# The first four steps of a software-pipelined four-layer kernel: load order, bias adds, stencil rows and weight splits

### What does this kernel compute?

```python
# layer 0: expert MLP, residual, layer norm
h = gelu(x @ Wi[e] + bi[e]); r = h @ Wo[e] + bo[e] + x
f = norm(r) * gamma[e] + beta[e]
# layer 1: stencil on the 256 x 256 grid, one Euler step
df = -(grad(A0*f, rows) + grad(A1*f, cols)) + 0.5 * (
    grad2(B0*f, rows) + grad2(B1*f, cols) + grad(grad(B2*f, cols), rows) + grad(grad(B2*f, rows), cols))
x2 = max(f + df * dt, 0)
# layer 2: one of three MLPs by c (c == 2 has three products, the others two), residual, norm
x3 = norm(x2 + mlp[c](x2)) * gamma2 + beta2
# layer 3: down, gelu, adapter of the domain, up, residual, norm
out = norm(x3 + up(adapter[d](gelu(down(x3))))) * gamma3 + beta3
```

### Which lines change?

In the first steps only: the expert index is worked out first and the loads start once it is there; the first item's input weights come in four chunks with a semaphore each (the layout in memory now has the chunk outside); the small constants come from SyncE's queue in steps 1 and 2, after the item's loads, and no longer from ScalarE's queue at the start. VectorE adds the output bias for items 0 and 1, from a third row loaded with gamma and beta. For items 0 and 1 the row products of the stencil take six matmuls with the rows unexchanged, and no copies and exchange. Layer 2's weights are loaded early in step 2, split by ScalarE at the end of step 2, and all low parts are made by VectorE in step 3. VectorE's order in steps 0 to 3 is new.

```diff
@@ sync @@
-            sp.wait_ge(index_step, INDEX_STEPS)
+            sp.wait_ge(index_step, EXPERT_STEP)
...
                     if is_step(j, odd, 0):
-                        sp.dma_start(wo_sb[0][:, BI:], wo[...][:, BI:]).then_inc(wi_ahead, 16)
-                        sp.dma_start(wi_sb[:, :, :I0 // 2], wi_e[:, :, :I0 // 2]).then_inc(wi_ahead, 16)
-                        sp.dma_start(wi_sb[:, :, I0 // 2:], wi_e[:, :, I0 // 2:]).then_inc(wi_loaded, 16)
+                        for c in range(CHUNKS):
+                            sp.dma_start(wi_sb[:, c], wi_e[:, c]).then_inc(first_wi[c], 16)
+                            if c == 0:
+                                sp.dma_start(wo_sb[0][:, BI:], wo[...][:, BI:]).then_inc(first_bi, 16)
...
-                    if is_step(j, odd, 0):
-                        load_x(at)
                     if is_step(j, odd, 1):
                         sp.dma_start(grid_sb[:], grids).then_inc(grids_loaded, 16)
+                    if is_step(j, odd, 2):
+                        layer2_raw_loads()
...
-                    if not is_step(j, odd, 0):
-                        load_x(at)
+                    load_x(at)
+                    if is_step(j, odd, 0):
+                        sp.wait_ge(index_step, INDEX_STEPS)
+                    if is_step(j, odd, 1):
+                        sp.dma_start(dt_sb[:], dt.partition_broadcast(P)).then_inc(dt_loaded, 16)
+                        sp.dma_start(ends_sb[:], ends).then_inc(consts_loaded, 16)
+                        sp.dma_start(const_sb[:], consts).then_inc(consts_loaded, 16)
+                    if is_step(j, odd, 2):
+                        layer23_loads()
+                        sp.dma_start(cols2_sb[:], cols2).then_inc(rows_loaded, 16)
+                        sp.dma_start(rows_sb[:], rows.partition_broadcast(P)).then_inc(rows_loaded, 16)
...
-                if is_step(j, odd, 2):
-                    layer23_loads()
@@ gpsimd @@
             def add_layer0_bias(at):
-                if not at.on:
+                if not at.on or isinstance(at.n, int) and at.n < 2:
                     return
...
-                if is_step(j, odd, 3):
-                    split_layer2()
@@ scalar @@
-            act.dma_start(const_sb[:], consts).then_inc(consts_loaded, 16)
-            act.dma_start(ends_sb[:], ends).then_inc(consts_loaded, 16)
-            act.dma_start(rows_sb[:], rows.partition_broadcast(P)).then_inc(rows_loaded, 16)
-            act.dma_start(dt_sb[:], dt.partition_broadcast(P)).then_inc(rows_loaded, 16)
-            act.dma_start(cols2_sb[:], cols2).then_inc(rows_loaded, 16)
...
-                if is_step(j, odd, 3):
-                    split_layer2(slice(1))
                 gelu_h(l0, range(4, IT))
                 x2_high(l2)
-                if is_step(j, odd, 3):
-                    split_layer2(slice(1, None))
...
                 split(new, range(CHUNKS // 2, CHUNKS))
+                if is_step(j, odd, 2):
+                    split_layer2()
@@ vector @@
+            def split_layer2(first, last):
+
+                for n, (buf, block, size) in enumerate(w2_raw[first:last], first):
+                    dve.wait_ge(w2_split_act, n + 1)
                     nc.vector.tensor_tensor(w2_lo[:, block:block + size, :], buf[:],
                                             w2_hi[:, block:block + size, :].bitcast(F32), ALU.subtract
                                             ).then_inc(w2_split_step, 1)
...
+            def add_first_bias(at):
+
+                dve.wait_ge(x_loaded[at.buf], 32)
+                nc.vector.tensor_tensor(x_sb[at.buf][:], x_sb[at.buf][:],
+                                        rows0_sb[at.buf][:, 2].unsqueeze(1).to_broadcast([P, ST, H]), ALU.add
+                                        ).then_inc(first_bias, 1)
...
+                first = isinstance(j, int) and 2 * j + odd < 4
+                if first:
+                    if l0.on and not ln0.on:
+                        add_first_bias(l0)
+                        split(new, range(CHUNKS))
+                        grid_factors()
+                        halved_sums()
+                    if ln0.on:
+                        scaled0(ln0)
+                        if l2.on:
+                            split_layer2(0, W2_FIRST)
+                            x2_low(l2)
+                            split_layer2(W2_FIRST, len(w2_raw))
+                        stencil_rows(ln0)
+                        if l0.n == 1:
+                            add_first_bias(l0)
+                    if ln0.on or not l0.on:
+                        split(new, range(CHUNKS))
+                    if l2.on:
+                        hidden_low(l2)
+                    if l0.on:
+                        layer0_statistics(l0)
+                    if ln0.on:
+                        stencil_columns(ln0)
+                    if l0.on:
+                        centred0(l0)
+                    if l2.on:
+                        add_layer2_beta()
+                    return
@@ tensor @@
             def rows_of_stencil(at):
 
-                pe.wait_ge(edges_swapped, 32 * (at.n + 1))
+                if is_unexchanged(at):
+                    pe.wait_ge(prep_step, PREP_STEPS * at.n + PREP_ROWS)
+                    wait(pe, final_step, at.n)
+                    for m, parts in enumerate((((TP0, p_plus, 0), (TM0_OWN, p_minus, 0), (TP_CORNER, p_plus, 1)),
+                                               ((TM_CORNER, p_minus, 0), (TP1_OWN, p_plus, 1), (TM1, p_minus, 1)))):
+                        for n, (matrix, operand, half) in enumerate(parts):
+                            mm = nc.tensor.matmul(l1_ps[:, m, :], const_sb[:, matrix], operand[:, half, :],
+                                                  start=(n == 0), stop=(n == 2))
+                    mm.then_inc(l1_mm, 1)
+                    return
...
                 first_l2 = isinstance(l2.n, int) and l2.n == 0
+                if is_step(j, odd, 2):
+                    pe.wait_ge(consts_loaded, 32)
+                    rows_of_stencil(ln0)
                 if first_l2:
                     project(l0, 1)
                     pe.wait_ge(w2_loaded, 32)
-                    pe.wait_ge(w2_split_step, len(w2_raw))
+                    pe.wait_ge(w2_split_step, W2_FIRST)
...
+                if first_l2:
+                    pe.wait_ge(w2_split_step, len(w2_raw))
                 if l2.on:
                     layer2_out(l2, c)
```

More of the change, by code:

```diff
@@ L67 @@
 EXPERT, MLP, ADAPTER, DOMAIN = (k * B for k in range(4))
-TP0, TP1, TM0, TM1, IDENT = range(5)
+TP0, TP1, TM0, TM1, IDENT, TP1_OWN, TM0_OWN, TP_CORNER, TM_CORNER = range(9)
+EXCHANGED = 2
 LN_STEPS, LN_RESID, LN_STATS = {0: 9, 2: 7, 3: 2}, 1, {0: 5, 2: 5, 3: 1}
@@ L113, in sem @@
             return ctx.enter_context(nc.semaphore(name))
-        const_sb = sb("const_sb", [P, 5, P])
+        const_sb = sb("const_sb", [P, 9, P])
         ends_sb = sb("ends_sb", [P, 2, 2, 4])
@@ L141, in program @@
         two = range(2)
-        wi_sb = sb("wi_sb", [P, KT, I0])
+        wi_sb = sb("wi_sb", [P, CHUNKS, KT, CHUNK])
         xT_sb = sb("xT_sb", [P, KT, S])
-        wi_hi, wi_lo = sb("wi_hi", [P, KT, I0], F32R), sb("wi_lo", [P, KT, I0], F32R)
+        wi_hi, wi_lo = (sb(name, [P, CHUNKS, KT, CHUNK], F32R) for name in ("wi_hi", "wi_lo"))
         xT_hi, xT_lo = sb("xT_hi", [P, KT, S], F32R), sb("xT_lo", [P, KT, S], F32R)
@@ L147, in program @@
         x_sb = [sb(f"x_sb{i}", [P, ST, H]) for i in two]
-        rows0_sb = [sb(f"rows0_sb{i}", [P, 2, H]) for i in two]
+        rows0_sb = [sb(f"rows0_sb{i}", [P, 3, H]) for i in two]
         b2b_sb = [sb(f"b2b_sb{i}", [P, 2]) for i in two]
@@ L181, in program @@
         shift3 = sb("shift3", [P, 1])
[L184 to L189, removed]
+        w2_raw = [(hA, W1_NR, NA), (x3[0], W1_TSR, ST), (y[0], W1_SR, ST), (y[1], W1_SR + ST, ST),
+                  (x3[1], W2_TSR, ST), (r[3], W3_SR, ST)]
+        assert sum(size for _, _, size in w2_raw) == L2_BLOCKS
+        W2_FIRST = 4
         h_ps = ps("h_ps", [P, 4, S])
@@ L204, in program @@
         w2_raw_loaded, wi_loaded = sem("w2_raw_loaded"), sem("wi_loaded")
-        wi_ahead = sem("wi_ahead")
+        first_xT, first_bi, first_wi = sem("first_xT"), sem("first_bi"), [sem(f"first_wi{c}") for c in range(CHUNKS)]
+        dt_loaded = sem("dt_loaded")
         wo_loaded = [sem(f"wo_loaded{i}") for i in two]
@@ L221, in program @@
         edges_act, edges_swapped = sem("edges_act"), sem("edges_swapped")
+        first_bias = sem("first_bias")
         x_bias_added, x2_bias_added, y_beta_added = (
@@ L255, in is_step, with is_unexchanged @@
             return isinstance(j, int) and 2 * j + odd == t
+        def is_unexchanged(at):
+            return isinstance(at.n, int) and at.n < EXCHANGED
         def is_last(at):
@@ L306, in load_x @@
                              ).then_inc(x_loaded[at.buf], 16)
-                sp.dma_start(rows0_sb[at.buf][:],
```

(74 more changed lines are left out.)

43 lines of the change are left out of this document (16 added, 27 removed).

### What did one profiled run look like?

How to read it: one execution, slowest core, us unless ns; L and a number is a source line. 1 busy time by engine, 2 the same in 40 slices (tenths; PEclk the granted TensorE clock), 3 DMA queues, 4 the chain that set the end, 5 groups by cost and what they waited for, 6 DMA issues and landing times.

```text
span 399.8 us, 9006 instructions
## 1 busy us (share of the span) xinstructions
PE 370.1 (93%) x2342; PEld 324.8 (81%) x2343; DVE 334.5 (84%) x752; ACT 247.4 (62%) x601; POOL 132.8 (33%) x224
## 2 busy tenths in 40 slices
PE   7898995999999899999999999999999999987871
PEld 5886875989898798989898988888898989876750
DVE  1369999999769999999995999999995977987474
ACT  1545291757649494949495585858592855646552
POOL 0101161314325261616160434343330613443441
PEclk9898998999999999999999999999999999999997
DMA  7996890919139492939492585859490943212413
GB/s 216 334 375 230 272 331 7 322 30 324 27 98 273 142 271 81 294 97 293 104 291 71 193 208 184 216 173 228 169 232 0 297 104 61 56 33 54 88 28 105
DMA packets 31694, 69.07 MB, mean 173 GB/s; under 512 B 9266, under 2 KB 11826, under 8 KB 27570
## 3 DMA queue, kind: packets, MB, share of 16 engines
q1 hardware_dynamic: 24178, 55.39, 39.8%
q0 software_dynamic: 6768, 12.32, 18.6%
q10 hardware_dynamic: 720, 1.00, 0.7%
HBM read 64.48 MB, written 4.19 MB: 172 GB/s over the span
## 4 chain that ended last, share of the span: by engine, by line
PE 44%; DVE 22%; issue 13%; ACT 5%; POOL 2%; DMA 1%; DVEq 1%; ACTq 0%; SPq 0%; POOLq 0%
PE o_ps L1055 12%; PE h_ps L1027 11%; PE l2o_ps L1027 6%; PE l2h_ps L1027 4%; DVE wi_lo L863 3%; PE l2h_ps L1105 3%; DVE r L778 2%; PE pair_ps L1069 2%; PE l_ps L1165 2%; DVE stats L784 2%; PE l_ps L1166 2%; DVE f L829 1%; ACT r L549 1%; PE pair_ps L1142 1%; DMA p_plus<-edges 1%
## 5 line engine op out<-in xcount | busy, mean ns | idle before, releaser
L1055 PE MATMUL o_ps<-wo_sb,hT 128*128 128x256 f32 x512 | 118.3, 386 | 2.3 <-ACT hT L580 2.3
L1055 PEld LDWEIGHTS o_ps<-wo_sb,hT 128*128 128x128 f32 x512 | 96.2, 192 | 16.0 <-issue 2.6
L580 ACT ACTIVATE hT<-h_ps,wo_sb 128x256 f32<-128x256 f32 x128 | 51.9, 474 | 71.8 <-PE h_ps L1027 66.7
L1027 PE MATMUL h_ps<-xT_hi,wi_lo 128*128 128x256 f32 x256 | 73.7, 288 | 3.7 <-DVE wi_lo L863 2.9
L1027 PE MATMUL h_ps<-xT_hi,wi_hi 128*128 128x256 f32 x256 | 73.1, 286 | 0.0
L1027 PE MATMUL h_ps<-xT_lo,wi_hi 128*128 128x256 f32 x256 | 73.0, 285 | 0.0
L1027 PEld LDWEIGHTS h_ps<-xT_hi,wi_lo 128*128 128x128 f32 x256 | 49.8, 194 | 4.5 <-issue 4.4
L416 POOL TENSOR_TENSOR rstd<-mv,minus_half 128x2 f32<-128x2 f32 x16 | 11.1, 696 | 116.8 <-DVE mv L791 116.8
L1027 PEld LDWEIGHTS h_ps<-xT_lo,wi_hi 128*128 128x128 f32 x256 | 49.8, 194 | 0.1
L1027 PEld LDWEIGHTS h_ps<-xT_hi,wi_hi 128*128 128x128 f32 x256 | 49.7, 194 | 0.0
L549 ACT ACTIVATE r<-r,norm_shift,rstd 128x256 f32<-128x256 f32 x64 | 35.1, 605 | 9.8 <-POOL norm_shift L409 9.8
(11 more groups left out here) (135 smaller groups left out, 883.1 us busy)
## 6 DMA issues: line engine op xcount, KB each, us to landing
wo_sb<-in_wo SPq DMA_DIRECT2D x15, 1028.0 KB, 9.2
wi_sb<-in_wi SPq DMA_DIRECT2D x15, 1024.0 KB, 6.0
xT_sb<-in_xT SPq DMA_DIRECT2D x16, 256.0 KB, 2.6
x_sb<-in_x SPq DMA_DIRECT2D x16, 256.0 KB, 9.7
rows_sb<-in_rows SPq DMA_DIRECT2D x16, 256.0 KB, 11.1
x_sb<-in_bias POOLq DMA_DIRECT2D x16, 256.0 KB, 10.0
x<-in_bias POOLq DMA_DIRECT2D x16, 256.0 KB, 6.8
y<-in_beta POOLq DMA_DIRECT2D x15, 256.0 KB, 9.4
```

What stands on the lines that cost most here:

```text
L580: nc.scalar.activation(hT[at.buf][:, it, :], h_ps[:, it % 4, :], ACT.Gelu, bias=wo_sb[at.buf][:, BI + it:BI + it + 1]).then_inc(h_act, 1)
L1027: mm = nc.tensor.matmul(target, lhs, rhs, start=(n == 0), stop=(n == len(passes) - 1))
L1055: mm = nc.tensor.matmul(o_ps[:, s, :], hT[at.buf][:, it, s * P:(s + 1) * P], wo_sb[at.buf][:, it * H:(it + 1) * H], start=(it == 0), stop= ...
```

### What were the times without the change?

| | before |
|---|---|
| time, median of 3 runs | 401.46 us (401.13 to 402.36) |
| the profiled execution | 401.49 us, span 399.8 us |
| TensorE busy | 370.1 us, 93% of the span |
| VectorE busy | 334.5 us, 84% |
| ScalarE busy | 247.4 us, 62% |
| GpSimd busy | 132.8 us, 33% |
| chain that ended last | TensorE 44%, VectorE 22%, issue 13%, ScalarE 5% |
| mean granted TensorE clock | 0.981 of full speed |

### Did it help?

New time over old: 1.0145, so slower.

The change made the kernel slower: 407.71 us, median of 4 runs (407.40 to 409.46), against 401.91 us before (median of 4 runs, the three of the table above and one more); the ratio is 1.0145, with a 95% interval from 1.0117 to 1.0172. The profiled execution took 409.46 us, 1.75 us above the median, so its rows show the loss somewhat large.

The account below looks back on a forecast made before the run. VectorE, never idle from about 30 us, was taken as the bound: scaling about 5 us earlier, 1.9 us lost after it, Euler step about 3.5 us earlier, perhaps a microsecond more; 401.5 - 4.5 = 397.0 us, range 392.5 to 400.2 us.

Parts of the forecast that it names:

- The first scaling comes 5 us earlier: VectorE's first scaling: starts near 28.3 us instead of 33.19, with the constants landing near 25.8 us.
- the forecast's 7.7 MB: Loads before the stencil constants: about 7.7 MB, 3.0 MB moved by 13 us and 367 GB/s after it.
- strongest way to the other side: Constants, last in one queue, land only at 31 us; scaling gains nothing, extra VectorE work makes 403 us; slower 0.05.
- From there VectorE loses 1.9 us net: First scaling to item 1's Euler step: 4.2 us saved, outweighed by added splits, second bias and waits; net 1.9 us lost.
- the forecast wrote 3.5: Item 1's Euler step on VectorE: comes about 3.5 us earlier.
- The wait for the projection: Item 1's statistics on VectorE, now before the column part: wait about 2.5 us for the projection.
- the hidden product of layer 2: Before item 1's Euler step: a wait of about 0.6 us for this product.
- VectorE is no longer slowed by GpSimd's splits: First scaling to item 1's Euler step: one small operation and two additions of 1.67 us (otherwise 0.6 each) save 4.2 us.
- the three splits taken over: VectorE takes over three splits from GpSimd, at 0.6 us per 512 columns: 2.4 us.
- TensorE starts near 8.9 us: TensorE's first product of weights: starts at about 8.9 us, where the warming matmuls end, instead of 11.87.

### Why was the prediction wrong?

**Main cause.** The change made the kernel 5.8 us slower because its new order tied five things into one chain in step 2: VectorE's stencil rows, then TensorE's row product, then the second half of the projection of the next item, then that item's statistics on VectorE, and only behind them the stencil's column part, which needed none of them. VectorE stood idle for 5.70 us in the profiled execution, and the Euler step of item 0 started at 53.73 us instead of 47.56. Breaking the chain at one link is enough: with only the column part moved ahead of the statistics the kernel took 402.12 us (ratio 1.0016 to before, interval across 1), and with only the row product moved behind the projection 403.04 us (1.0035, interval just above 1). In both, the Euler step of item 0 was back at 48 us, while VectorE's added work and the new place of the loads were unchanged. With both it took 403.70 us.

**"The first scaling comes 5 us earlier" was wrong.** It started at 33.06 us, against 33.19 before. The forecast let the queue run at full rate and put the constants' arrival at 25.8 us; VectorE waited for them until 30.07 us, and took 3.0 us from there to the scaling, not 2.5. The queue couldn't be filled so early: only 189 GB/s were moved in the first 13 us (232 before), about 2.5 MB, because the last of the four chunks landed at 12.3 us, and the next item's loads, which wait for its split, were issued at 13.73 us, as before the change (13.62). Also the bytes ahead of the constants are not all that share the engines with them: item 2's loads were issued from 24.49 us on, before the constants had landed. By the measured rates (2.5 MB by 13 us, 372 GB/s after it) the forecast's 7.7 MB would have been through at about 27 us, an estimate; the remaining 3 us fall together with those later loads. And the residual did not need the constants: its projection had ended at 23.8 us, but VectorE's wait for them stood ahead of it. With that wait behind the statistics the scaling could have started about 1.7 us earlier, an estimate from the 1.73 us that VectorE waited; no run tried it. With the constants loaded at the start, and the column part first, the scaling started at 30.44 us and the kernel took 399.51 us (0.9939 to before). So about half of the forecast 5 us was there to be had, 1.7 us of it by the place of the constants; the other microsecond came and went between executions, with the landing of the last chunk (12.3 us after the change, 11.1 and 11.3 in two later kernels that issue it at the same time). The forecast named this as its strongest way to the other side (constants at 31 us, 403 us), but gave slower only one chance in twenty.

The Trainium skill, page "DMA: Bandwidth & Descriptors", section "Issuing engines are not separate DMA queues", says that issuing from several engines only saves the issuing sequencer's time. The gain from ScalarE's queue here does not speak against it: what changed was when the constants were issued, ahead of some 7 MB instead of behind them.

**"From there VectorE loses 1.9 us net" was wrong, and it is the bigger miss.** From the first scaling to the Euler step of item 1 the kernel before took 37.2 us, so the forecast was 39.1; it took 44.6 us (33.06 to 77.69). (5 us less 1.9 is 3.1 us, where the forecast wrote 3.5; that slip is small beside the miss.) The wait for the projection was seen but put at 2.5 us; it was 5.70 us. A wait of 2.5 us is what comes out with the row products at full clock, 0.43 us each. TensorE had just waited 3.68 us for VectorE's rows, and from 38 to 44 us the granted clock was 0.50, which is the 1.2 GHz level of the two (1.2 and 2.4 GHz): the six took 0.85 us each. With matmuls of zeros in that idle time the clock was 1.00 and the wait 2.79 us, close to the forecast; but the kernel still took 407.21 us, since the chain was still there. The page "TensorE: Matmul & The Clock Gate" of the Trainium skill, section "What's actually happening", says that idleness throttles the array and activity releases it; both stretches agree.

**What followed the late Euler step was left out.** ScalarE runs its relu between two pairs of gelus, so a late Euler step stops the gelus, and with them TensorE's hidden product, which waited for ScalarE 7.1 us in steps 3 and 4 (0.3 us in these steps before). VectorE then waited another 2.23 us for `x2T_hi`, the high part of layer 2's input, and 1.09 us for the hidden product of layer 2. In the forecast only the last stood, with 0.6 us. These 2.7 us and the 3.2 us by which the wait for the projection was put too low make up the 5.5 us between 39.1 and 44.6, to 0.4 us. The wait for `x2T_hi` is not the late Euler step's alone: with the row product behind the projection it was still 2.02 us, with the Euler step at 47.81 us, and with both moves 2.23. There TensorE had finished the projection early and stood idle 4.84 us ahead of the last part of its hidden product, against 0.78 us with only the column part moved, where VectorE waited 0.86 us. That fits the order that moved both being no faster than one move alone.

**"VectorE is no longer slowed by GpSimd's splits" was right.** The addition that took 1.67 us took 0.69 us, an operation on two columns that took 2.32 us beside a split on GpSimd took 0.16, and the three splits taken over cost about what was said. VectorE's busy time is the same, 334.4 against 334.5 us. The Trainium skill, page "SBUF — State Buffer", section "SBUF: two separate sides", says that GpSimd and a VectorE operation with two SBUF inputs exclude each other on a shared port pair; these rows agree.

**"TensorE starts near 8.9 us" was right** (9.11 us instead of 11.87), and worthless by itself, as the forecast said: VectorE set the pace.

What stays open is how much the slow clock cost in a typical execution: the profiled one was 1.75 us above the median, and the medians with and without the matmuls of zeros differ by 0.5 us, less than their intervals tell apart. Open too is why loading the constants at the start gained 2.6 us at the median (402.12 to 399.51) when the profiled executions show 0.4 and 0.2 us at the Euler steps.

### To carry to other kernels

When engines run in program order, look for each wait at what stands behind it and needs nothing of it; moving 3.5 us of ready work ahead of one wait was worth 5.6 us here. Pulling a product forward on TensorE, ahead of half a projection that another engine waited for, cost 4.7 us, because the product's own input wasn't ready. When a load is to come earlier, follow what lets it be issued, not only the bytes in front of it: here the next item's loads waited for the last chunk's split. Put small constants that a first step needs ahead of the bulk loads, and an engine's wait for them directly ahead of their first use (this last step no run here tried).

### What did the hardware show that was not expected?

Four loads of 256 KB issued within 2.5 us did not land evenly: they took from 3.0 to 6.2 us, and the last lay 3 us behind the third, while 1.6 MB issued after it shared the DMA engines. The same chunk landed at 12.3, 11.1 and 11.3 us in executions of three kernels that issue it at the same time, and at about 10.3 us with the loads behind it held back. Six matmuls behind an idle time of 3.68 us ran at half clock for 5.3 us, after which it came back; in another execution, behind an idle time of 3.67 us, the first three of them ran at 0.43 to 0.6 us and the others at 0.85; in a third, behind only 2.90 us, all six took 0.85 us. An operation of VectorE on two columns took 2.32 us while GpSimd made a split, and 0.15 to 0.16 us otherwise.
